# One-hot marks in two passes, with the candidate products between the two index broadcasts

## The diff under test

ScalarE makes the marks of a unit in two passes of 128x512, first those of the high digit, then those of the low digit, each behind a wait for its own broadcast and each with its own signal. TensorE issues the high broadcast of round r, then the candidates of round r-1, then the low broadcast of round r. The high broadcast and the candidates wait for high marks, the low broadcast for low marks. GpSimd's product still waits for the low marks.

```diff
-                def broadcast(k, u):
+                def broadcast(k, u, low):
                     n = groups_of(k)
                     c, half, grp = u // n, u % n // 8, u % 8
-                    if u % n == 0:
+                    if u % n == 0 and low == 0:
                         pe.wait_ge(s_q, 64 * (PARTS * (k - 1) + c + 1))
-                    wait(pe, s_hot, UNITS * (k - 1) + u)
-                    nc.tensor.matmul(pair[:, 0, :], pick[:, grp, :], terms[c][:, half, 0, :], start=True, stop=True)
-                    nc.tensor.matmul(pair[:, 1, :], pick[:, grp, :], terms[c][:, half, 1, :], start=True, stop=True)\
-                        .then_inc(s_bp, 1)
+                    if low:
+                        wait(pe, s_hot, UNITS * (k - 1) + u)
+                    else:
+                        wait(pe, s_high, UNITS * (k - 1) + u)
+                    nc.tensor.matmul(pair[:, low, :], pick[:, grp, :], terms[c][:, half, low, :], start=True, stop=True)\
+                        .then_inc(s_bp if low else s_bph, 1)
...
                     wait(pe, s_cs, done + u - 1)
-                    pe.wait_ge(s_hot, done + u + 1)
+                    pe.wait_ge(s_high, done + u + 1)
...
                             if r < n:
-                                broadcast(k, r)
+                                broadcast(k, r, 0)
                             if 1 <= r < n + 1:
                                 candidates(k, r - 1, parity)
+                            if r < n:
+                                broadcast(k, r, 1)
                             if LAG <= r < n + LAG:
                                 accumulate(k, r - LAG)
...
                 def mark(k, u):
+                    act.wait_ge(s_bph, UNITS * (k - 1) + u + 1)
+                    wait(act, s_kept, UNITS * (k - 1) + u + 1 - RING)
+                    nc.scalar.activation(marks[u % RING][:, 0, :], pair[:, 0, :], ACT.Relu, bias=slot_bias[:],
+                                         scale=-1.0).then_inc(s_high, 1)
                     act.wait_ge(s_bp, UNITS * (k - 1) + u + 1)
-                    wait(act, s_kept, UNITS * (k - 1) + u + 1 - RING)
-                    nc.scalar.activation(marks[u % RING][:], pair[:], ACT.Relu, bias=slot_bias[:],
+                    nc.scalar.activation(marks[u % RING][:, 1, :], pair[:, 1, :], ACT.Relu, bias=slot_bias[:],
                                          scale=-1.0).then_inc(s_hot, 1)
```

More of the change, by code:

```diff
@@ L670, in phase_b @@
         s_hot = sem("b_one_hot")
+        s_high = sem("b_high_one_hot")
+        s_bph = sem("b_high_index_broadcast")
         s_cp = sem("b_candidates")
```

## The computation

```python
h = _L0_tok_ref(x, W_lin, b_lin, cls_token)
h = h + _L0_attn_ref(_layernorm(h), ...)
x2 = _layernorm(h)
for i in range(16):
    gate_feature = x2 * pe[i] @ gate_w + gate_b
    gate_weight, gate_idx = jax.lax.top_k(gate_feature, 96)
    gate_weight = jax.nn.softmax(gate_weight, axis=-1)
    gathered = jnp.take_along_axis(x2, gate_idx, axis=-1)
    y = y + _moe_mlp(gathered * gate_weight, eg_w[i], eu_w[i], ed_w[i])
```

## Where the time went without the edit

| what | value |
|---|---|
| median of 3 runs | 16704.07 us (16701.99 to 16704.83) |
| profiled execution, its own time | 16704.08 us |
| its span | 16702.3 us |
| TensorE (PE) busy | 15000.8 us, 90% |
| VectorE (DVE) busy | 15945.6 us, 95% |
| ScalarE (ACT) busy | 13673.9 us, 82% |
| GpSimd (POOL) busy | 12478.0 us, 75% |
| marks, 128x1024 on ScalarE | 4728 passes, mean 1107 ns |
| cand, 128x512 on ScalarE | 4728 passes, mean 591 ns |
| chain that ended last | DVE 61%, PE 14%, ACT 9%, issue 9%, POOL 6% |

### Its profile

The page is one execution under the profiler, slowest core; times in us unless marked ns, Lnnn a source line. Parts: engine busy times, 40 slices in busy tenths (PEclk is TensorE's granted clock), DMA queues, the critical chain, the costliest instruction groups (busy, mean ns, idle before and its releaser), DMA issues.

```text
span 16702.3 us, 340832 instructions
## 1 busy us (share of the span) xinstructions
PE 15000.8 (90%) x66115; PEld 8869.3 (53%) x67356; DVE 15945.6 (95%) x86345; ACT 13673.9 (82%) x28061; POOL 12478.0 (75%) x13934
## 2 busy tenths in 40 slices
PE   5999999999999999999999999988888888888888
PEld 2555555555555555555555555545545454554545
DVE  7999999999999999999999999999999999999996
ACT  4888888888888888888888888888888888888887
POOL 4777777777777777777777777777777777777776
PEclk7999999999999999999999999999999999999999
DMA  1000000101010000000000000000000000000000
GB/s 42 20 22 19 22 20 20 22 19 23 20 22 20 22 20 22 21 22 21 22 19 23 20 21 21 16 15 14 15 15 15 14 15 15 14 15 15 15 14 13
DMA packets 751100, 318.75 MB, mean 19 GB/s; under 512 B 583940, under 2 KB 663780, under 8 KB 748324
## 3 DMA queue, kind: packets, MB, share of 16 engines
q1 hardware_dynamic: 748515, 291.90, 8.2%
HBM read 91.69 MB, written 44.14 MB: 8 GB/s over the span
## 4 chain that ended last, share of the span: by engine, by line
DVE 61%; PE 14%; ACT 9%; issue 9%; POOL 6%; ACTq 0%; POOLq 0%; DVEq 0%; DMA 0%; SPq 0%; another core or an unknown queue 0%
DVE idx L1593 24%; DVE w L1588 19%; DVE g L1607 18%; PE acc L979 4%; PE p_cand L966 2%; ACT marks L1231 2%; ACT cand L1237 2%; PE p_misc L1063 1%; PE p_misc L941 1%; POOL cand L1468 1%; PE pair L954 1%; POOL act L1463 1%; POOL fate L1435 1%; PE p_h L1015 1%; ACT fate L1214 1%
## 5 line engine op out<-in xcount | busy, mean ns | idle before, releaser
L1468 POOL TENSOR_TENSOR cand<-marks,cand 128x512 f32<-128x512 bf16 x4728 | 5497.7, 1163 | 1571.8 <-ACT cand L1237 1563.6
L1593 DVE FIND_INDEX8 idx<-w,g 128x8 uint16<-128x192 f32 x19008 | 6444.2, 351 | 0.0
L1231 ACT ACTIVATE marks<-pair,slot_bias 128x1024 bf16<-128x1024 f32 x4728 | 5234.8, 1107 | 958.1 <-PE pair L954 954.9
L1588 DVE MAX8 w<-g 128x8 f32<-128x192 f32 x19008 | 5768.9, 344 | 243.8 <-POOL g L1443 243.7
L979 PE MATMUL acc<-cand,gather 128*128 128x512 f32 x9456 | 4912.1, 603 | 327.1 <-ACT gat L1243 303.1
L1607 DVE MATCH_REPLACE8 g<-w,g 128x192 f32<-128x192 f32 x14256 | 4768.0, 342 | 0.0
L966 PE MATMUL p_cand<-marks,xbd 128*128 128x512 bf16 x14028 | 3867.7, 383 | 8.7
L1237 ACT ACTIVATE cand<-p_cand 128x512 f32<-128x512 f32 x4728 | 2793.2, 591 | 68.6 <-PE p_cand L966 68.2
L1443 POOL TENSOR_TENSOR g<-g,fate 128x384 f32<-128x384 f32 x1584 | 1579.7, 997 | 1242.0 <-ACT fate L1214 1222.1
L979 PEld LDWEIGHTS acc<-cand,gather 128*128 128x128 f32 x9456 | 1753.9, 191 | 1202.4 <-ACT gat L1243 400.8
L966 PEld LDWEIGHTS p_cand<-marks,xbd 128*128 128x128 bf16 x14184 | 1386.3, 98 | 1709.5 <-issue 67.0
(11 more groups left out here) (160 smaller groups left out, 16205.1 us busy)
## 6 DMA issues: line engine op xcount, KB each, us to landing
terms<-digits SPq DMA_DIRECT2D x594, 128.0 KB, 2.3
terms<-squares SPq DMA_DIRECT2D x594, 128.0 KB, 2.4
xbd<-parts_scratch SPq DMA_DIRECT2D x4752, 3.0 KB
patches_b<-in_patches SPq DMA_DIRECT2D x62, 591.0 KB, 4.1
xin<-x_scratch SPq DMA_DIRECT2D x100, 96.0 KB, 1.9
xsh<-x_scratch SPq DMA_DIRECT2D x99, 96.0 KB, 2.0
h1t<-h_scratch SPq DMA_DIRECT2D x99, 96.0 KB, 2.0
out_rows<-res SPq DMA_DIRECT2D x99, 96.0 KB, 1.9
```

Of the source, the lines that this page charges most:

```text
L1231: nc.scalar.activation(marks[u % RING][:], pair[:], ACT.Relu, bias=slot_bias[:], scale=-1.0).then_inc(s_hot, 1)
L1468: nc.gpsimd.tensor_tensor(cand[u % DEEP][:], marks[u % RING][:, 1, :], cand[u % DEEP][:], ALU.mult).then_inc(s_kept, 1)
L1588: nc.vector.max(tops[i], feats[i]).then_inc(s_sort, 1)
L1593: op = nc.vector.max_index(idx[:, 2 * pair + i, 8 * r:8 * r + 8], tops[i], feats[i])
```

## Forecast, written ahead of the run

VectorE was taken to set the pace, idling beside images for work hanging on the TensorE-ScalarE pipeline (373 us reclaimable). From about 16,704 us, 55 us came off for the earlier signal, no cost added: 16,650 us, range 16,560 to 16,745.

## Timing with the edit

New time over old: 1.0275, so slower.

| | before | after |
|---|---|---|
| median | 16703.86 us (16701.99 to 16704.83, 4 runs) | 17162.84 us (17157.73 to 17166.35, 4 runs) |
| ratio | | 1.0275, 95% interval 1.0257 to 1.0292 |
| mean granted clock of TensorE | 0.968 | 0.951 |

What follows compares the result with a forecast made beforehand.

Steps and rivals of the forecast that it cites:

- Which stretch: Whole run: only the stretch beside images, up to about 10,600 us, reacts; afterwards VectorE sets the pace and nothing changes.
- The price of the second pass: ScalarE's queue: two 512-wide marks passes take about as long as one 1024-wide, plus a wait of at most 75 ns.
- Who is late: Image stretch: marks ending some 0.1 us later, about 25 us in 6000, fall in rounds that TensorE bounds anyhow.
- My worst case: ScalarE late in rounds with exponentials and removals: 0.1 us in some 20 rounds of 62 steps, about 16,830 us; slower 0.17.
- Its milder form: The same added ScalarE delay with half of it hidden, put at 16,750 us.
- The early signal: TensorE's 138 waits for marks: up to 0.5 us less each, some 69 us in 6000, 115 overall; half taken, 55 us.
- The late low broadcast: Low broadcast behind three candidate products: marks end some 0.1 us later; 219 ScalarE waits in 6000 us make about 25 us.

## Afterwards

### Why the prediction was wrong

The main cause of the measured 459 us: the second pass of the marks brings a fixed cost of 0.14 us per unit into ScalarE's queue (its instructions in their fixed order), and beside images the rounds pay it in full. With the two passes alone, one wait, one signal and the old order on TensorE, the kernel took 17118.2 us against 16697.93, 420 us more. With the change complete but both passes made cheap (a copy that leaves out the bias and the Relu, 591 to 597 ns for 682 to 687) it took 16727.63 us; TensorE and GpSimd then work on other values, which the other two of these kernels do not change. With no split at all and an unrelated copy in the queue, which holds it 0.18 us, it took 17257.72 us, 556 more. The small rest of the 459 us is, by the medians, the balance of some 74 us that came with the extra signals and waits and some 30 us that the new order gave back.

The forecast was 16,650 us, range 16,560 to 16,745: a gain of 55 us from the earlier signal and no term for any cost. The kernel took 17162.84 us.

**Which stretch.** I said that only the stretch beside images can react, since afterwards VectorE sets the pace. Right: a round grew by 0.150 us there and by 0.011 us after it.

**The price of the second pass.** This step failed first. I held that two passes take the queue about as long as one, 75 ns more at most, and put nothing for it into the sum (75 ns in 2928 rounds would have been 220 us), reading the time to the next start behind a 1024-wide mark (1.00 us) and behind a 512-wide copy (0.47 us). But the copy has no per-partition bias and the marks have one. A marks pass of 512 took 682 to 687 ns, and the next started 0.57 us after it, so two hold the queue 1.14 us and not 0.94. The rows tell it apart: same width, 591 ns as a copy and 687 as Relu with a bias tile; and at full width 1107 against 1017 when the bias and the Relu were left out. (No run leaves out only one of the two.) As copies, two passes held the queue 0.96 us and one 0.91, so a second one cost 0.05 there and not 0.14. The Trainium skill, in "ScalarE: Activation LUTs", section "What ACT_TABLE_LOAD costs", puts an ACTIVATE with a pointer bias at about 280 ns + 0.833 ns per element and one with immediates at 186 ns plus the same per element, with back-to-back ones overlapping by 93. The trace agrees in the gap (687 - 591 = 96 ns, against 280 - 186 = 94) and in the slope ((1107 - 687) / 512 = 0.82 ns); the lengths themselves are some 20 ns below the formulas (687 against 707, an estimate from the page), and the overlap was a little larger here, 0.11 us (0.68 - 0.57). Those figures give 280 - 93 = 187 ns, an estimate, for what the second pass adds to the queue, and 140 were measured.

**Who is late.** I held that ScalarE's extra time would fall into rounds that TensorE bounds anyhow, and gave 125 us as the worst, with 20 rounds in each of 62 steps paying 0.1 us. This failed by more than the price did: the 0.14 us came out as 0.150 us in the round, over all 2928 image rounds. ScalarE was busy only 84% of the stretch, but its idle time per round did not shrink, 0.575 us after 0.580. Everything that VectorE waits for there (exponentials, the comparisons behind its removals) stands in ScalarE's fixed order behind the marks, and those waits took 0.133 of the 0.150 us. My worst case had the right late engine and was too small in both its factors, 20 rounds of 48 and 0.1 us. (Its milder form was also added up wrong: half of 125 on top of 16,704 is 16,766 us, not 16,750.)

**The early signal.** I expected up to half of TensorE's 131.7 us of waiting for marks to go, and 55 us of time from it. The waiting fell to 69.7 us, as forecast, but no time came of it. With two passes, the old order and no early signal that wait was 188.0 us, and the kernel took 17118.2 us; with the early signals and the same order it took 17192.19. In the changed kernel TensorE waited for ScalarE elsewhere instead: for the copy of `acc` 168.5 us against 108.7 before the change, for the activations of the experts' hidden values 81.1 against 12.7. It still ran behind the same queue, only at another place in it.

**The late low broadcast.** I priced it at 0.1 us, some 25 us in 6000, in rounds that do not count, and left it out of the sum. ScalarE's waits for broadcasts stayed, at 312.8 us in 6000 against 311.7, and with the split and its signals kept but both broadcasts ahead of the candidates the kernel took 17192.19 us, 29 us more. So in this change the order cost nothing that shows. The split itself hides it: with one pass and the new order alone these waits doubled to 664.3 us and the kernel took 17574.67 us.

**The knee.** With one pass made 0.09 us shorter (its bias and Relu left out) the kernel took 16598.05 us, 103 us less; 0.14 us more cost 420. Of the 0.09 us some 0.05 became idle time of ScalarE, 0.628 us per round for 0.580. The loss side was steeper than the gain side, and a forecast centred on a small gain should have leaned to slower.

**Open.** How much of the cost per round is the queue itself and how much comes by way of TensorE's clock (next section but one) was not isolated. Among the four runs of the two passes alone the time rose as the clock fell: 17104.69 us at 0.964, 17113.25 at 0.963, 17123.16 at 0.962 and 17192.98 at 0.958. Which of the two drives the other no run here shows. Why the extra signals and waits cost some 74 us is open too.

### What to carry to other kernels

Before splitting an instruction, read its fixed cost from rows of the same form (same bias kind, not a plain copy) and from start to start. An engine at 84% busy can pass on all of an added cost, if what the busiest engine waits for stands behind the new work in a fixed order: look at the busiest engine's waits and at whose queue ends them. An earlier signal brings nothing where the engine that gets it then waits at a later place of the same queue.

### What the runs showed of the hardware

TensorE's granted clock fell with ScalarE's delays, which I had not expected: 0.968 before, 0.951 with the change, 0.958 to 0.964 with the two passes alone, 0.956 to 0.957 with the unrelated copy in ScalarE's queue, and 0.971 to 0.973 in the runs of the two kernels whose marks were made without bias and Relu. The chip gave 1.2 or 2.4 GHz (0.50 or 1.00), so a mean of 0.951 is 9.8% of the span at the lower level against 6.4% before, some 610 us more. Windows of 1 us of the changed kernel show one fall (first columns: stretch, length, then busy us of PE, PEld, DVE, ACT, POOL; then the clock):

```profile
6312.00:6313.00 1.00, 0.13 (x1) 0.00 (x0) 1.00 (x5) 1.00 (x4) 1.00 (x3) 1.00 0.02 8
...
6314.00:6315.00 1.00, 0.34 (x1) 0.30 (x2) 1.00 (x7) 1.00 (x4) 0.98 (x2) 1.00 0.00 0
6315.00:6316.00 1.00, 0.95 (x3) 0.29 (x3) 1.00 (x7) 0.29 (x1) 0.64 (x1) 0.97 0.00 0
6316.00:6317.00 1.00, 1.00 (x4) 0.30 (x3) 1.00 (x5) 0.69 (x1) 1.00 (x2) 0.50 0.00 0
...
6319.00:6320.00 1.00, 1.00 (x6) 0.87 (x5) 1.00 (x5) 0.00 (x0) 1.00 (x1) 0.82 0.00 0
```

And TensorE's own timeline there (start, length):

```profile
6314.65 1.12 PE L983 MATMUL acc<-cand,gather 128*128 128x512 f32 x2 [2.52 <-ACT gat L1252]
6315.83 1.36 PE L970 MATMUL p_cand<-marks,xbd 128*128 128x512 bf16 x3
...
6317.42 1.91 PE L983 MATMUL acc<-cand,gather 128*128 128x512 f32 x2
...
6321.41 0.81 PE L970 MATMUL p_cand<-marks,xbd 128*128 128x512 bf16 x3
```

TensorE stood idle 2.52 us for ScalarE's eviction of `acc`, worked on at the full clock until about 6316, and then had half the clock for some 3 us: the three candidate products took 1.36 us instead of 0.81, the sum over the slots 1.91 instead of 1.02. Waits of this kind took 168.5 us in 6000 after and 108.7 before. The Trainium skill ("TensorE: Matmul & The Clock Gate", section "What's actually happening") says that the throttled state is the default and activity lifts it; this trace agrees, as the fall follows an idle stretch and the clock returns with work. From 4000 to 10,000 us TensorE was busy 5532.54 / 1707 = 3.241 us per round before and 5446.67 / 1637 = 3.327 after, though its products are the same. So a delay on ScalarE goes with dearer work on TensorE, where nothing was added.
